# The second stage's gate weights as an eleventh unit of the first stage's weight buffers

**Trace summary.** One profiled execution on the slowest core, in us unless ns is written; L12 is line 12 of the kernel. 1 busy time (PEld: TensorE's weight loads), 2 busy tenths in 40 slices (PEclk: granted clock), 3 DMA queues, 4 the chain that ended last, 5 costly groups with the idle time before them and its releaser, 6 DMA issues. The chain is left out here.

```text
span 1926.1 us, 26655 instructions
## 1 busy us (share of the span) xinstructions
PE 1783.5 (93%) x8000; PEld 1457.0 (76%) x8001; DVE 801.0 (42%) x1210; ACT 598.6 (31%) x692; POOL 788.0 (41%) x890
## 2 busy tenths in 40 slices
PE   6999999999999999999999999994999758887993
PEld 5888888888888788878888888883777647666883
DVE  8853420000102454444553545444666465244441
ACT  2311111111112343334443344433433124243330
POOL 0007777767775565654332333330000003444221
PEclk9999999999999999999999999996888759998997
DMA  5223333322223666665665676667353248797655
GB/s 205 102 99 90 90 90 95 95 82 77 93 93 121 211 216 199 212 198 191 215 225 194 232 249 222 210 224 268 131 191 115 96 163 251 177 262 208 170 130 150
DMA packets 126911, 319.79 MB, mean 166 GB/s; under 512 B 23005, under 2 KB 23380, under 8 KB 126732
## 3 DMA queue, kind: packets, MB, share of 16 engines
q1 hardware_dynamic: 78444, 183.45, 27.2%
q0 software_dynamic: 46928, 132.47, 24.8%
q10 hardware_dynamic: 1440, 2.62, 0.4%
HBM read 226.92 MB, written 96.49 MB: 168 GB/s over the span
## 5 line engine op out<-in xcount | busy, mean ns | idle before, releaser
L751 PE MATMUL ps_y<-w_hi,xT_lo 128*128 128x512 f32 x1600 | 628.8, 393 | 8.1 <-DVE w_lo L557 2.5
L753 PE MATMUL ps_y<-w_hi,xT_hi 128*128 128x512 f32 x1600 | 625.0, 391 | 0.0
L752 PE MATMUL ps_y<-w_lo,xT_hi 128*128 128x512 f32 x1600 | 624.1, 390 | 0.0
L697 DVE SCALAR_TENSOR_TENSOR msg<-msg,winv,part_hi 128x1024 f32 x176 | 225.6, 1282 | 355.1 <-ACT part_hi L514 355.1
L496 ACT ACTIVATE y_out<-ps_y 128x512 f32<-128x512 f32 x200 | 119.9, 599 | 780.7 <-PE ps_y L753 771.8
L751 PEld LDWEIGHTS ps_y<-w_hi,xT_lo 128*128 128x128 f32 x1600 | 301.0, 188 | 78.1 <-issue 11.1
L753 PEld LDWEIGHTS ps_y<-w_hi,xT_hi 128*128 128x128 f32 x1600 | 300.9, 188 | 63.8
L752 PEld LDWEIGHTS ps_y<-w_lo,xT_hi 128*128 128x128 f32 x1600 | 301.1, 188 | 62.2
L419 POOL DMA_INDIRECT msg<-y_scratch,row_idx x176 | 185.2, 1052 | 338.5 <-PE ps_u L796 300.3
L557 DVE TENSOR_TENSOR w_lo<-w_stage,w_hi 128x1024 fp32r<-128x1024 f32 x80 | 94.4, 1217 | 325.8 <-ACT w_hi L490 325.8
L352 POOL DMA_INDIRECT slot_scratch<-rec_buf,scat_idx x160 | 203.9, 1275 | 62.9 <-issue 44.8
(11 more groups left out here) (243 smaller groups left out, 2070.2 us busy)
## 6 DMA issues: line engine op xcount, KB each, us to landing
y_scratch<-y_out SPq DMA_DIRECT2D x190, 256.0 KB, 2.1
w_stage<-w_all SPq DMA_DIRECT2D x80, 512.0 KB, 5.1
e_stage<-w SPq DMA_DIRECT2D x64, 512.0 KB, 5.3
u_scratch<-u_sb SPq DMA_DIRECT2D x20, 512.0 KB, 3.0
sum_scratch<-x SPq DMA_DIRECT2D x11, 512.0 KB, 3.0
u_sb<-u_scratch SPq DMA_DIRECT2D x10, 512.0 KB, 4.1
u_rows<-u_scratch SPq DMA_DIRECT2D x10, 512.0 KB, 5.0
y_root<-y_scratch SPq DMA_DIRECT2D x10, 512.0 KB, 5.8
```

Source lines behind the costliest of these rows:

```text
L697: nc.vector.scalar_tensor_tensor(m, m.bitcast(F32), winv[:, ds(g, 1)], part_hi[:, j, :].bitcast(F32), ALU.mult, ALU.subtract)
L751: nc.tensor.matmul(ps_y[:, (half * T + t) % 4, :], lo, w_hi[half][:, k, :], start=(k == 0), stop=False)
L752: nc.tensor.matmul(ps_y[:, (half * T + t) % 4, :], hi, w_lo[half][:, k, :], start=False, stop=False)
L753: i = nc.tensor.matmul(ps_y[:, (half * T + t) % 4, :], hi, w_hi[half][:, k, :], start=False, stop=(k == KT - 1))
```

**Timings so far.**

| what | value |
|---|---|
| median of 3 runs | 1923.17 us (1922.12 to 1926.03) |
| profiled execution, its own time | 1927.62 us |
| its span | 1926.1 us |
| TensorE busy | 1783.5 us, 93% |
| VectorE busy | 801.0 us, 42% |
| ScalarE busy | 598.6 us, 31% |
| stage one's products, three groups of 1600 matmuls | 628.8, 625.0 and 624.1 us |
| stage two's first of three product groups, 160 matmuls | 74.3 us, mean 464 ns |
| a stage-one weight load of 512 KB, issue to landing | 5.1 us, median of 80 |

**Task.**

```python
u = x @ root + bias + sum over r of mean_r(x[src] -> dst) @ weight[r]   # 8 relations, x after a layer norm
z = jnp.concatenate([u, x], axis=1) @ w_gate + b_gate                   # w_gate: 2048 x 1024
h = jnp.tanh(u) * z + x * (1.0 - z)
x = x_in + h
x = x + ffn(layernorm(x))      # router over 9, the best 2 of 8 experts, one pass-through gate
```

**Modification.** The half of w_gate that multiplies u is appended to the array of dense units. Stage one loads it as unit 10, and splits its first half. The buffers stay allocated in stage two, which splits the second half and multiplies from them. Stage two's own buffers and loads of these weights are gone.

```diff
-    UNITS = w_all.shape[0]
+    UNITS = w_all.shape[0] - 1
...
+        weights = ExitStack()
+        w_stage = sb(weights, "w_stage", [P, 4, 2, H], F32)
+        w_hi = [sb(weights, f"w_hi{i}", [P, KT, H], F32R) for i in range(2)]
+        w_lo = [sb(weights, f"w_lo{i}", [P, KT, H], F32R) for i in range(2)]
...
-                                if u + 1 < UNITS and t in (3, 5, 7, 9):
+                                if t in (3, 5, 7, 9):
                                     load_w(u + 1, half, (t // 2 - 1,))
...
-                                if 2 * GA + 1 < n < 2 * UNITS and t in (1, 3, 5, 7):
+                                if 2 * GA + 1 < n and t in (1, 3, 5, 7):
                                     split_hi(n, 1 - half, parts=(t // 2,))
...
-                        if s % T in (2, 4, 6, 8) and 2 * GA + 1 < n < 2 * UNITS:
+                        if s % T in (2, 4, 6, 8) and 2 * GA + 1 < n:
                             split_lo(n, n % 2, (s % T // 2 - 1,))
...
-                        pool.dma_start(wg_stage[:, k % 4, :], wg_t[:, k, :]).then_inc(g_wg[k % 4], 16)
...
+                    def last_high(q):
+                        act.wait_ge(s_w[q], 16 * 2 * (UNITS + 1))
+                        nc.scalar.activation(w_hi[1][:, 2 * q:2 * q + 2, :], w_stage[:, q, :, :], ACT.Copy).then_inc(s_whi, 1)
+
+                    for q in range(4):
+                        last_high(q)
                     high_u(0)
                     act.wait_ge(g_par[0], 48)
                     nc.scalar.activation(rows_hi[:, :], rows[:, :], ACT.Copy).then_inc(g_rhi, 1)
-                    wg_high(0)
                     high_u(1)
-                    for k in range(1, KT):
-                        wg_high(k)
...
+                    last_low(0)
+                    last_low(1)
                     make_u(0)
+                    last_low(2)
+                    last_low(3)
                     make_u(1)
                     low_u(0)
                     dve.wait_ge(g_rhi, 1)
...
-                    wg_low(0)
                     low_u(1)
-                    for i in range(1, KT):
-                        wg_low(i)
...
-                                if t == 0 and h == 0:
-                                    pe.wait_ge(g_wlo, k + 1)
+                                if t == 0 and h == 1 and k % 2 == 0:
+                                    pe.wait_ge(s_wlo, 4 * (2 * UNITS + 1) + k // 2 + 1)
...
+                                nc.tensor.matmul(ps_z[:, h, :], uT_lo[:, t % 2, c], w_hi[h][:, k, :], start=False, stop=False)
```

More of the change, by code:

```diff
@@ L18, in build_program @@
-def build_program(nc, x, src, dst, typ, w_all, bias, w_gate_u, b_gate, router_w, router_b, w1, w2, out):
+def build_program(nc, x, src, dst, typ, w_all, bias, b_gate, router_w, router_b, w1, w2, out):
     from contextlib import ExitStack
@@ L101, in inverse_root @@
                 step(nc.vector.tensor_tensor(y_new, y, a, ALU.mult))
+        weights = ExitStack()
+        w_stage = sb(weights, "w_stage", [P, 4, 2, H], F32)
+        w_hi = [sb(weights, f"w_hi{i}", [P, KT, H], F32R) for i in range(2)]
+        w_lo = [sb(weights, f"w_lo{i}", [P, KT, H], F32R) for i in range(2)]
+        s_w = [sem(f"w_loaded{i}") for i in range(4)]
+        s_whi, s_wlo = sem("w_hi_made"), sem("w_lo_made")
         with ExitStack() as ph:
@@ L106, in build_program @@
             xT_lo = sb(ph, "xT_lo", [P, KT, NP], F32R)
-            w_stage = sb(ph, "w_stage", [P, 4, 2, H], F32)
-            w_hi = [sb(ph, f"w_hi{i}", [P, KT, H], F32R) for i in range(2)]
-            w_lo = [sb(ph, f"w_lo{i}", [P, KT, H], F32R) for i in range(2)]
             y_out = sb(ph, "y_out", [P, 2, H], F32)
@@ L164, in build_program @@
             s_xlo = sem("xT_lo_made")
-            s_w = [sem(f"w_loaded{i}") for i in range(4)]
-            s_whi = sem("w_hi_made")
-            s_wlo = sem("w_lo_made")
             s_half = sem("half_multiplied")
@@ L839, in build_program @@
             xn2T = sb(ph, "xn2T", [P, D], F32)
-            wg_hi = sb(ph, "wg_hi", [P, KT, D], F32R)
-            wg_lo = sb(ph, "wg_lo", [P, KT, D], F32R)
-            wg_stage = sb(ph, "wg_stage", [P, 4, D], F32)
             rw = sb(ph, "rw", [P, KT, NX1], F32)
@@ L858, in build_program @@
             g_par = [sem(f"params_loaded{i}") for i in range(2)]
-            g_wg = [sem(f"wg_loaded{i}") for i in range(4)]
-            g_whi, g_wlo = sem("wg_hi_made"), sem("wg_lo_made")
             g_cst = sem("phase2_constants")
@@ L966, in copy_n2 @@
                         nc.scalar.activation(xn2T[:, :], ps_tn[:, :, :].rearrange("p a n -> p (a n)"), ACT.Copy).then_inc(g_n2c, 1)
-                    def wg_high(k):
-                        act.wait_ge(g_wg[k % 4], 16 * (k // 4 + 1))
-                        nc.scalar.activation(wg_hi[:, k, :], wg_stage[:, k % 4, :], ACT.Copy).then_inc(g_whi, 1)
+                    def last_high(q):
[3 more added lines that the diff above has]
+                        last_high(q)
                     high_u(0)
@@ L1011, in low_u, with last_low @@
                                                 uT_hi[:, t % 2, :].bitcast(F32), ALU.subtract).then_inc(g_ulo, 1)
-                    def wg_low(k):
-                        dve.wait_ge(g_whi, k + 1)
-                        nc.vector.tensor_tensor(wg_lo[:, k, :], wg_stage[:, k % 4, :], wg_hi[:, k, :].bitcast(F32), ALU.subtract).then_inc(g_wlo, 1)
+                    def last_low(q):
+                        dve.wait_ge(s_whi, 4 * (2 * UNITS + 1) + q + 1)
+                        nc.vector.tensor_tensor(w_lo[1][:, 2 * q:2 * q + 2, :], w_stage[:, q, :, :],
+                                                w_hi[1][:, 2 * q:2 * q + 2, :].bitcast(F32), ALU.subtract).then_inc(s_wlo, 1)
                     def difference(t):
@@ L1097, in gate @@
                             for k in range(KT):
-                                if t == 0 and h == 0:
-                                    pe.wait_ge(g_wlo, k + 1)
+                                if t == 0 and h == 1 and k % 2 == 0:
+                                    pe.wait_ge(s_wlo, 4 * (2 * UNITS + 1) + k // 2 + 1)
                                 c = slice(k * P, (k + 1) * P)
-                                nc.tensor.matmul(ps_z[:, h, :], uT_lo[:, t % 2, c], wg_hi[:, k, w], start=False, stop=False)
-                                nc.tensor.matmul(ps_z[:, h, :], uT_hi[:, t % 2, c], wg_lo[:, k, w], start=False, stop=False)
-                                m = nc.tensor.matmul(ps_z[:, h, :], uT_hi[:, t % 2, c], wg_hi[:, k, w], start=False, stop=(k == KT - 1))
+                                nc.tensor.matmul(ps_z[:, h, :], uT_lo[:, t % 2, c], w_hi[h][:, k, :], start=False, stop=False)
+                                nc.tensor.matmul(ps_z[:, h, :], uT_hi[:, t % 2, c], w_lo[h][:, k, :], start=False, stop=False)
+                                m = nc.tensor.matmul(ps_z[:, h, :], uT_hi[:, t % 2, c], w_hi[h][:, k, :], start=False, stop=(k == KT - 1))
                         m.then_inc(g_z, 1)
@@ L1136, in _ @@
                     router(T - 1)
+        weights.close()
         with ExitStack() as ph:
@@ L1684, in lay_out @@
     return dict(x=g["x"], src=g["src"], dst=g["dst"], typ=g["edge_type_8"],
-                w_all=np.concatenate([g["L0_gnn_weight"], g["L0_gnn_root"][None], g["L0_gnn_w_gate"][None, d:]]),
-                bias=g["L0_gnn_bias"][None], w_gate_u=g["L0_gnn_w_gate"][:d], b_gate=g["L0_gnn_b_gate"][None],
+                w_all=np.concatenate([g["L0_gnn_weight"], g["L0_gnn_root"][None], g["L0_gnn_w_gate"][None, d:], g["L0_gnn_w_gate"][None, :d]]),
+                bias=g["L0_gnn_bias"][None], b_gate=g["L0_gnn_b_gate"][None],
                 router_w=g["L0_ffn_router_w"], router_b=g["L0_ffn_router_b"][None], w1=g["L0_ffn_w1"], w2=g["L0_ffn_w2"])
```

**After the run.** New time over old: 0.9942, so faster.

The changed kernel takes 1915.16 us (median of 8 runs, 1909.42 to 1920.34) against 1924.72 us of the kernel before (median of 8 runs beside it): a ratio of 0.9942 with a 95% interval from 0.9927 to 0.9957. That is 9.6 us less by the medians, 11.2 us by the ratio, and 8 to 14 us by the interval. The profiled execution has a span of 1913.7 us, where that of before had 1926.1 us.

What follows compares the result with a forecast made beforehand. The prediction took the seam between the stages as the bound, with the first gate product waiting for weights loaded and split there. A 10.5 us saving less 2 us of queue cost gave 8.5 us: 1914.7 us, range 1909.5 to 1919.8.

Steps and rivals of the forecast that it cites:

- The saving: At the stage seam, the first gate product ends at 1344.6 to 1347.1 instead of 1356.43: 9.3 to 11.8 us less.
- The product's size: First gate product in stage two: 14.6 us, taken from a product that started at the low clock, 1375.90 to 1390.46.
- The cost of a weight load just ahead of the last read of u: SyncE's queue, end of stage one: 0.4 us of issue and up to some 3 us of queueing, taken as 2 us.
- The net: Whole kernel: saving of 10.5 us less 2 us for the added weight load, 8.5 us.
- later tiles keep their distances: Stage two after the first product: later tiles follow in order at unchanged distances, so the saving reaches the end.
- The way to a slower end: Stage one's last half: four added splits delay messages 9.1 us, with 2.5 us queueing giving 1925.5 us; chance of slower 0.04.

**Why the prediction was right in its sum.**

The main cause of the measured outcome is that the first tile's product in stage two no longer waits for its weights. Before, it ran from 1332.57 to 1356.43, 23.9 us, with 5.8 us of visible waits for low parts of the weights and 21 of its 50 matmuls at the low clock (0.63 to 0.80 us each); after, it takes 14.0 us, with 8 such matmuls. With the 4 MB of weights loaded once more in stage two for nothing, the product kept 15.5 us; with only stage one's part of the change, and stage two's loads and splits as before, it took 24.8 us. So it is the wait that went, and not only the traffic. The sum came out partly by luck, since two of its terms were too small in opposite directions.

- The saving was put at 9.3 to 11.8 us: a start at 1330 to 1332.5 on the time scale of before, and a product of 14.6 us. Measured from the first memset of stage two, VectorE's first instruction there, the start moved from 15.00 to 12.78 us, which is 1330.35 on that scale, and the product, up to ScalarE's first copy of its result z, shrank by 9.83 us: 12.05 us together, above the top of the estimate. The start came at the early end of its estimate, and it is the DMA traffic of the old weight loads that had held it: with that traffic back it was 15.55 us. The product's size was borrowed from a later tile's product, with 8 matmuls of 0.63 us; this one had 6.
- The cost of a weight load just ahead of the last read of u was put at 2 us. It was 2.57 us: VectorE's last add of u in stage one came 5.98 us after TensorE's last row of message products instead of 3.41. With the two DMAs swapped in the changed kernel it was 3.86, so 2.1 us are the place in the queue. The Trainium skill says on the page "DMA: Bandwidth & Descriptors", section "Queues, rings and completion order", that each DMA engine takes descriptors in the order of its ring; the trace agrees, as the read took 5.6 us behind the load and 4.0 us ahead of it, by the DMA view.
- The net was thus put at 8.5 us. At the seam, from that last message row to the first copy of z, it was 9.50 us (46.87 to 37.37). Both terms were sized low, by 1.55 us (against 10.5) and 0.57 us, and the errors partly cancel.
- The step that did not hold in the traces is that later tiles keep their distances. From the first to the tenth copy of z they took 166.61 us before and 163.56 us after. This cannot be called an effect of the change: the kernel before with the added work in stage one alone, and with stage two's code untouched, had 158.77 us. The profiled spans differ by 12.4 us, which is 9.50 at the seam, less 0.55 that stage one ended later, and 3.05 and 0.40 us by which the nine distances and the rest of the kernel were shorter. The medians differ by 9.6 us, close to the 9.50 of the seam; with 11.2 us by the ratio and an interval of 8 to 14 us, so close an agreement is chance.
- The way to a slower end, four added splits in the last half that delay the messages, did not show: the last message row began at 1310.15 with them and at 1310.02 in a kernel without any work on these weights. With the added work of stage one alone the kernel took 1926.21 us, a ratio of 1.0019 (1.0003 to 1.0035). That part is a small loss by itself; of the 4.3 us that its seam is longer, 2.2 are the late add of u.

What stays open is the size of the smaller terms in the total. The traffic's share, 2.8 us of later start, and that of the place in the queue, 2.1 us, are seen in one trace each; the ratios of the kernel with the weights loaded once more and of the one with the DMAs swapped, 0.9941 and 0.9943, cannot be told from the 0.9942 of the change.

**What to carry to other kernels.**

At a passage between stages, ask which operand the first product of the new stage waits for, and whether buffers and engines of the old stage have room to have it ready; the averages of the page, with TensorE at 93% before and after, do not show it. A prefetch at the end of a stage shares a queue with the transfers that end that stage, so put the transfer that others wait for first; here that moved the waiting add by 2.1 us. And read a change of 10 us interval by interval at fixed marks, since unchanged code elsewhere scattered by 8 us between traces.

**What the runs showed of the hardware.**

Nearly the same code of stage two took between 158.5 and 166.6 us from the first to the tenth copy of z in six traces; the two with exactly the code of before had 158.8 and 166.6. Three windows over that stretch, of the kernel before, of the change, and of the kernel before with stage one's part alone (columns: window, its length, busy time of PE, PEld, DVE, ACT and POOL with counts, granted TensorE clock as a share of full speed, DMA share, GB/s):

```profile
1356.00:1523.00 167.00, 162.51 (x726) 129.63 (x726) 101.46 (x204) 51.20 (x49) 0.00 (x0) 0.87 0.42 144
```

```profile
1347.00:1511.00 164.00, 159.46 (x727) 127.56 (x726) 101.47 (x204) 51.20 (x49) 0.00 (x0) 0.89 0.43 147
```

```profile
1360.00:1520.00 160.00, 155.53 (x731) 124.62 (x731) 101.48 (x204) 51.51 (x50) 0.00 (x0) 0.91 0.44 151
```

The work is nearly the same, 101.5 us of VectorE and 51 us of ScalarE in each; TensorE's busy time and the granted clock differ, 0.87, 0.89 and 0.91. Between two products TensorE does only transposes and small router matmuls; after them the third tile's product of the changed kernel began with rows of 0.79 to 0.63 us, at a granted clock of 0.50 (1367.5 to 1371.2), the lower level of 1.2 GHz, and came back to 0.39 us a row at 1.00 (1372 to 1381), 2.4 GHz, part of the way through. In the kernel before the clock fell inside the first product too: behind its third wait, 2.3 us, the matmuls went from 0.39 back to 0.79 and 0.63 us. The first product had 6 matmuls of 0.63 us with the change, 10 with the read of u put first and 12 with the weights loaded once more, although its own code is the same in all three. The Trainium skill says on the page "TensorE: Matmul & The Clock Gate", section "Part 1: The HAM clock gate (the "warmup" mystery)", that the number of slow matmuls of one kernel varies from run to run. Here each kernel was traced once, so no trace shows it for one kernel; that the same product had 6, 10 and 12 in three kernels fits it.
